# Layer 1's score banks get three of their 32 masks per unit from VectorE, in a two-layer graph attention kernel

### What does this kernel compute?

```
h = relu(layernorm(x))
q, k, v = projections of h, split into 8 heads
scores = q @ k.T / sqrt(32), masked where adj is 0
attn = softmax(scores);  o = (attn @ v) @ w_out + bias
layer 0: x = x + o + layernorm(o) * gamma + beta      (q, k, v without bias)
layer 1: x = x + o                                    (q, k, v with bias)
```

### Which lines change?

A third letter, V, stands for DVE. In layer 1's string (units 16 to 30; the last unit has a string of its own, untouched) tiles 9, 25 and 28 become V, and eight other letters change between S and T, so that PE lays 9 masks instead of 11, ACT 20 instead of 21 and DVE 3. In layer 0's string tiles 16 and 17 swap S and T. DVE's mask copy for tile n is issued two places ahead of that tile, behind the row maximum of its place, and waits for the exponential that empties the bank; PE waits for it on a semaphore of its own. Apart from that, fourteen places of other work are moved, most by one or two quarters; these hold in both layers. The diff whole:

```diff
@@ -46,37 +46,37 @@
 EPS = 1e-5
 CONSTS = 16 * 9
 QK_AT = ((2, 2), (2, 3), (3, 0), (3, 2), (3, 3), (4, 1), (4, 2), (4, 3))
-QK_HIGH_AT = ((3, 0), (3, 3), (4, 1), (5, 0))
-QK_LOW_AT = ((3, 0), (4, 0), (4, 2), (5, 1))
+QK_HIGH_AT = ((3, 0), (4, 0), (4, 1), (5, 0))
+QK_LOW_AT = ((3, 1), (4, 0), (4, 2), (5, 1))
 V_AT = ((5, 0), (5, 2), (5, 3), (6, 0))
 ODD_PV_AT = ((0, 1), (1, 0))
-EVEN_PV_AT = ((5, 1), (6, 2))
+EVEN_PV_AT = ((5, 2), (6, 2))
 SUMS_AT = (2, 0)
 LAST_HALF_AT = ((2, 1), (2, 2), (3, 0), (3, 3), (4, 3), (5, 3), (6, 3), (7, 3))
 LAST_RECIP_AT = (6, 1)
 LAST_SPREAD_AT = (5, 2)
 OUT_AT = ((6, 3), (7, 0), (7, 2), (7, 3))
 CENTRE_AT = ((6, 2), (7, 0), (7, 3), (7, 3))
-UNIT_AT = ((6, 0), (6, 0), (6, 0), (6, 0))
-SCALE_AT = ((6, 1), (6, 2))
+UNIT_AT = ((6, 0), (6, 0), (6, 0), (6, 1))
+SCALE_AT = ((6, 0), (6, 1))
 FINISH_AT = ((7, 0), (7, 2))
-ODD_EVICT_AT = (3, 0)
-EVEN_EVICT_AT = (7, 1)
-V_EVICT_AT = ((6, 0), (6, 1))
+ODD_EVICT_AT = (1, 3)
+EVEN_EVICT_AT = (7, 0)
+V_EVICT_AT = ((5, 2), (6, 1))
 SUMS_EVICT_AT = (2, 0)
 PROJECTION_AT = (7, 2)
 TURN_AT = ((0, 0), (1, 2))
 TURN_HIGH_AT = ((0, 1), (1, 2))
-TURN_LOW_AT = ((0, 1), (1, 3))
-ODD_MAX_AT = (0, 2)
-ODD_NEGATE_AT = (0, 2)
+TURN_LOW_AT = ((0, 3), (1, 3))
+ODD_MAX_AT = (0, 3)
+ODD_NEGATE_AT = (0, 3)
 EVEN_MAX_AT = (6, 2)
 EVEN_NEGATE_AT = (6, 2)
-RECIPROCALS_AT = (3, 2)
+RECIPROCALS_AT = (3, 1)
 NORMALISE_AT = ((5, 1), (6, 0))
 STATS_AT = ((2, 2), (2, 2))
 MOMENTS_AT = (3, 3)
-RESULT_STATS_AT = ((0, 2), (1, 2))
+RESULT_STATS_AT = ((0, 0), (1, 2))
 RESULT_MOMENTS_AT = (1, 3)
 V_BY_VECTOR = (0, 0)
 PV_BY_VECTOR = (0, 0)
@@ -84,7 +84,7 @@
 K_BANKS = 3
 
 
-LAID_BY = ('TSSSTSSSSTSTTSSTTSTSSSTSSTSTTTTT', 'SSSTSSSSSSTTSSTSTSTTSSSTSSTSSSTT', 'SSTTSTTSTTSTTSTTSTTSTTSTTSTTSTTT')
+LAID_BY = ('TSSSTSSSSTSTTSSTSTTSSSTSSTSTTTTT', 'STSTSSSSSVTSSSTSSTSTSTSSSVSSVSTT', 'SSTTSTTSTTSTTSTTSTTSTTSTTSTTSTTT')
 POOL_CONSTS = 8
 BIAS_AT = (1, 0)
 WARM_EARLY, WARM_LATE = 18, 14
@@ -134,14 +134,14 @@
 
 def laid_by(t, n):
 
-    return {"S": "scalar", "T": "tensor"}[pattern(t)[n]]
+    return {"S": "scalar", "T": "tensor", "V": "vector"}[pattern(t)[n]]
 
 
 def masks_laid(t, n):
 
-    first, layer = LAID_BY[0].count("S"), t.layer(0)
-    per = LAID_BY[layer].count("S")
-    return t.count(per, 0, layer * BATCH * (first - per) + pattern(t)[:n + 1].count("S"))
+    by, layer = pattern(t)[n], t.layer(0)
+    first, per = LAID_BY[0].count(by), LAID_BY[layer].count(by)
+    return t.count(per, 0, layer * BATCH * (first - per) + pattern(t)[:n + 1].count(by))
 
 
 def exp_before(t, n):
@@ -301,7 +301,7 @@
         max_turned, neg_max_done = sem("max_turned"), sem("neg_max_done")
         v_ready, v_done = sem("v_ready"), sem("v_done")
 
-        mask_laid = sem("mask_laid")
+        mask_laid, mask_set = sem("mask_laid"), sem("mask_set")
         score_k_ready, prob_done = sem("score_k_ready"), sem("prob_done")
         half_done, sum_done = sem("half_done"), sem("sum_done")
         late_half_done, late_sum_done = sem("late_half_done"), sem("late_sum_done")
@@ -726,6 +726,12 @@
                 nc.vector.tensor_scalar(neg_max[:], work[0][0:4 * TILES, 0:PARTS], -1.0 / S_SCALE, None,
                                         ALU.mult).then_inc(neg_max_done, 1)
 
+            def set_mask(t, n):
+
+                if laid_by(t, n) == "vector":
+                    need(dve, prob_done, exp_before(t, n))
+                    nc.vector.tensor_copy(score_k[n % K_BANKS][:], mask_k[:, n % TILES, :]).then_inc(mask_set, 1)
+
             def reciprocals(t):
 
                 need(dve, sums_turned, t.count(32, 0))
@@ -910,6 +916,11 @@
                         if t.has(1):
                             max_of(t, s, q)
                         evictions(nc.vector, t, s, q)
+                        n = 4 * s + q + 2
+                        if n < 32 and t.has(0):
+                            set_mask(t, n)
+                        if n >= 32 and t.has(1):
+                            set_mask(t.next(), n - 32)
                         if t.c <= LAST:
                             work_of(t, s, q)
                 if t.has(-1) and t.c <= LAST:
@@ -948,10 +959,11 @@
 
                     need(pe, max_placed[s // 4], t.count(16, 1))
                 bank = score_k[(4 * s + q) % K_BANKS]
-                laid = laid_by(t, 4 * s + q) == "scalar"
+                by = laid_by(t, 4 * s + q)
+                laid = by != "tensor"
                 if laid:
 
-                    need(pe, mask_laid, masks_laid(t, 4 * s + q))
+                    need(pe, mask_laid if by == "scalar" else mask_set, masks_laid(t, 4 * s + q))
                 else:
 
                     need(pe, prob_done, exp_before(t, 4 * s + q))
```

### What does the profiler show before the change?

One profiled execution on the slowest core, in us unless ns is written; L12 is line 12 of the kernel. 1 busy time (PEld: TensorE's weight loads), 2 busy tenths in 40 slices (PEclk: granted clock), 3 DMA queues, 4 the chain that ended last, 5 costly groups with the idle time before them and its releaser, 6 DMA issues.

```text
span 1355.5 us, 25133 instructions
## 1 busy us (share of the span) xinstructions
PE 1307.9 (96%) x7534; PEld 578.0 (43%) x7534; DVE 1124.3 (83%) x3029; ACT 1162.7 (86%) x2137; POOL 1138.8 (84%) x785
## 2 busy tenths in 40 slices
PE   6899999999999999999999999999999999999998
PEld 2334444444444444444444434444444444444433
DVE  4877898898898898898988887888887888887766
ACT  3398988888888898888889989999999999999884
POOL 5188799999999999999999998988888988888881
PEclk8799999999999999999999999999999999999999
DMA  5322233423333423334323344233333423333312
GB/s 178 86 62 67 70 85 98 111 77 86 92 84 106 109 56 97 88 95 110 91 73 99 97 116 110 71 92 98 87 98 110 108 69 94 101 85 84 94 49 63
DMA packets 103222, 123.50 MB, mean 91 GB/s; under 512 B 19376, under 2 KB 69552, under 8 KB 103088
## 3 DMA queue, kind: packets, MB, share of 16 engines
q1 hardware_dynamic: 103088, 121.91, 33.3%
HBM read 53.48 MB, written 17.29 MB: 52 GB/s over the span
## 4 chain that ended last, share of the span: by engine, by line
PE 76%; POOL 8%; DVE 6%; ACT 6%; issue 4%; DMA 0%; DVEq 0%; POOLq 0%; ACTq 0%
PE pv L985 16%; PE score_k L959 14%; PE score_q L969 13%; PE work L1020 11%; PE work L1050 6%; PE score_k L958 5%; PE work L998 4%; POOL half_sum L512 3%; PE work L1066 3%; ACT prob L655 3%; DVE unused L717 2%; POOL prob_sum L516 2%; DVE x_res L771 2%; PE work L1005 2%; ACT centred L615 1%
## 5 line engine op out<-in xcount | busy, mean ns | idle before, releaser
L717 DVE CUSTOM_DVE_ANT_0 unused<-score_q,mask_q 128x512 bf16<-128x512 f32 x1024 | 682.9, 685 | 181.5 <-PE score_q L969 178.8
L655 ACT ACTIVATE prob<-score_k 128x512 f32<-128x512 f32 x1024 | 588.4, 590 | 110.8 <-PE score_k L959 107.6
L512 POOL TENSOR_TENSOR half_sum<-prob 128x1024 f32<-128x1024 f32 x247 | 591.5, 2395 | 50.8 <-ACT prob L655 28.4
L959 PE MATMUL score_k<-stack 97*128 97x512 f16 x1024 | 391.8, 383 | 10.4 <-ACT score_k L624 10.2
L516 POOL TENSOR_TENSOR prob_sum<-half_sum 128x512 f32<-128x512 f32 x247 | 330.4, 1338 | 84.8 <-PE work L998 67.6
L969 PE MATMUL score_q<-stack 96*128 96x512 f16 x1024 | 391.9, 383 | 8.1 <-DVE row_max L717 4.8
L624 ACT ACTIVATE score_k<-mask_k 128x512 f32<-128x512 bf16 x598 | 357.1, 601 | 18.0
L985 PE MATMUL pv<-prob,v 128*32 128x512 f32 x2048 | 246.6, 599 | 0.0
L959 PEld LDWEIGHTS score_k<-stack 97*128 97x128 f16 x1024 | 99.8, 97 | 173.9 <-issue 82.8
L958 PE MATMUL score_k<-mask_k,ident_b 128*128 128x512 bf16 x426 | 162.8, 382 | 1.5 <-ACT prob L655 1.3
L969 PEld LDWEIGHTS score_q<-stack 96*128 96x128 f16 x1024 | 100.9, 99 | 128.5 <-DVE row_max L717 41.2
(11 more groups left out here) (120 smaller groups left out, 1470.5 us busy)
## 6 DMA issues: line engine op xcount, KB each, us to landing
stack<-qk_parts SPq DMA_DIRECT2D x384, 128.0 KB, 2.4
x_in<-x SPq DMA_DIRECT2D x32, 512.0 KB, 6.9
x_res<-x SPq DMA_DIRECT2D x32, 512.0 KB, 5.3
recip<-recip_rows SPq DMA_DIRECT2D x62, 256.0 KB
x<-x_res SPq DMA_DIRECT2D x16, 512.0 KB, 3.3
out<-x_res SPq DMA_DIRECT2D x15, 512.0 KB, 3.2
prob<-w_qkv SPq DMA_DIRECT2D x2, 768.0 KB, 7.5
prob<-adj SPq DMA_DIRECT2D x1, 1024.0 KB, 8.2
```

The costliest lines, as they stand in the source:

```text
L512: pool.tensor_tensor(half_sum[:], prob[:, h, 0:2, :], prob[:, h, 2:4, :], ALU.add).then_inc(half_done, 1)
L655: nc.scalar.activation(prob[:, s, q, :], score_k[(4 * s + q) % K_BANKS][:], ACT.Exp, scale=1.0 / (ROOT * S_SCALE)).then_inc(prob_done, 1)
L717: nc.vector.tensor_tensor_reduce(out=unused[:, q % 2, :], in0=score_q[q % 2][:], in1=mask_q[:, q, :], scale=1.0, scalar=-3.0e38, op0=ALU.a ...
L959: nc.tensor.matmul(bank[:], k_stack[t.parity(0)][0:STACK + 1, s, PARTS * q:PARTS * (q + 1)], q_stack[t.parity(0)][0:STACK + 1, s, :], star ...
```

### How fast was the old version?

| | |
|---|---|
| time, median of 3 runs | 1357.95 us (1356.88 to 1360.11) |
| the profiled execution, its own time | 1357.38 us |
| its span in the trace | 1355.5 us |
| PE busy | 1307.9 us, 96% |
| ACT busy | 1162.7 us, 86% |
| POOL busy | 1138.8 us, 84% |
| DVE busy | 1124.3 us, 83% |
| PE's share of the chain that ended last | 76% |
| mask matmuls by PE | 426 |
| mask copies by ACT | 598 |

### Did it help?

Change in run time: -0.51%.

| | before | after |
|---|---|---|
| median time, six runs of each kernel | 1356.47 us | 1350.62 us (1347.3 to 1351.49) |
| ratio | | 0.9949, 95% interval 0.9938 to 0.9959 |
| the profiled execution, its own time | 1357.38 us | 1351.31 us |
| its span | 1355.5 us | 1349.2 us |

The ratio with its interval is taken over all six runs of each kernel: 0.51% faster, some 6.9 us of 1357 (5.6 to 8.4 by the interval). The two medians alone are 5.85 us apart, 0.43%. The forecast, 1357.95 to 1352.0 us, was 0.44% faster.

What follows compares the result with a forecast made beforehand. The prediction took PE to bound the kernel in both layers. From 1357.95 us it took 6.3 us for PE and 0.5 for ACT's relief and gave back 0.8, forecasting 1352.0 us, range 1345.5 to 1358.5.

Steps and rivals of the forecast that it cites:

- PE bounds, and a mask matmul costs the distance between two starts: PE is busy 9.93 to 10.00 of every 10 us in layer 1; each mask matmul removed frees 0.21 us, not 0.38.
- The same gain in all 15 units of layer 1's string: Two mask matmuls fewer in each of layer 1's 15 units, 30 in all, free 6.3 us of PE.
- DVE's copies lie off the path since DVE waits 6.4 us per unit: Layer 1: three DVE copies, 2.1 us per unit, mostly fit in its 6.4 us of waiting for score_q before row maxima.
- The price given back for them, 0.8 us: Layer 1: 0.8 us added to the time for moments when DVE's copy or a delayed row maximum holds PE.
- ACT's relief worth 0.5 us: Layer 1: score matmuls' waits for ACT's mask copies shrink, at most 7 us over 15 units; 0.5 us counted.
- The moved extras set at zero: Moved work in 32 units may win or lose some tenths of a us in each; counted as zero.
- The way to the other side: DVE's exponential waits stall PE 0.6 us per layer 1 unit; extras cost layer 0 0.2 us each; about 1364 us; slower 0.12.
- the masks' term: Layer 1's masks gain 6.0 us in all: 6.3 of PE, 0.5 of ACT, 0.8 given back.

### Why was the prediction right, and where a step of it was not?

**PE bounds, and a mask matmul costs the distance between two starts: right.** The prediction priced a mask matmul at 0.21 us, the distance to the next start, and not at its duration of 0.38 us. The changed kernel with DVE's three masks given to PE took 39.71 us for an ordinary unit of layer 1 and not 39.06: 0.65 us for three, 0.217 us each. The new masks alone, without the moved places, shortened the unit from 39.65 to 39.17 us, 0.48 us, where two matmuls make 0.43 us. This is the main cause of the measured outcome: nine instead of eleven mask matmuls per unit on the engine that sets the pace, with another engine that can take them. With the old masks put back and the moved places kept, the kernel was 0.18% faster than before (ratio 0.9982) and not 0.51% (0.9949). The Trainium skill, page "TensorE: Matmul & The Clock Gate", section "Wait — 56ns, not 53.3ns?", gives 215.7 ns between the starts of matmuls with 512 columns at full clock; these runs agree.

**The same gain in all 15 units of layer 1's string: too large.** The prediction had 6.0 us from the masks in all (6.3 of PE, 0.5 of ACT, 0.8 given back). Measured as time, the masks brought 0.24% alone, some 3.3 us, and 0.33% on top of the places, some 4.5 us. By unit lengths in the trace, the ten ordinary units of layer 1 gained 5.99 us, 0.60 us each, of which 0.48 us are the masks' and 0.11 us the places'. The three units at the change of layer lost 1.31 us in the profiled execution. There DVE also finishes layer 0's units: a normalisation of 2.66 us and a gamma scaling of 1.75 us stood one behind the other, PE waited 1.97 us for the row maximum behind them, and the granted clock then fell to 0.50 for some us. That unit took 44.78 us. With DVE's three masks given to ACT the wait at the same place was 2.08 us, the clock stayed at 1.00 and the unit took 42.85 us, so some 1.9 us of it, more than the whole 1.31 us, go with the clock. Otherwise the place of the scaling only moves the waits about: with it put back the wait was 0.20 us, but there were waits of 0.80 and 1.40 us for mask copies behind it, and the kernel took 1350.7 us, a ratio of 0.9952 to the kernel before against 0.9949.

**DVE's copies lie off the path since DVE waits 6.4 us per unit: right as to the outcome, not enough as to the reason.** The 2.07 us of copies per unit cost an ordinary unit nothing that can be seen: two matmuls fewer brought their whole 0.43 us and a little more. The price given back for them, 0.8 us, was about right for the copies themselves: PE's matmuls waited for one in two cases, 1.0 us. But with each copy made twice the unit grew by 1.07 us and the kernel to 1364.78 us (ratio 1.0056), and PE waited for 33 of the 45 second copies at its weight loads, where it had waited for 5 of the single ones. DVE's waits for `score_q` before the change were some twelve a unit, of 0.5 us on average and 1.9 us at most, and such a sum says nothing of the place. What counts is when a copy ends against the matmul two places on, and most single copies were in time by less than the 0.72 us that a second one adds. One place was also misread: the third copy starts at 911.1 us in the unit that the prediction looked at, just behind its windows, which end at 910 us; DVE was busy for 7.51 of the next 10 us, so nothing came of it.

**ACT's relief worth 0.5 us: of the right size, and the limit behind it is real.** The masks' 0.48 us per unit less 0.43 us for two matmuls leaves 0.05 us, some 0.7 us in 15 units, as the most that one ACT copy less can have brought; no run has it alone. The 4.8 us that score matmuls waited for ACT's mask copies in ten units had already gone down to 1.2 us with the old masks and the moved places. With DVE's masks on ACT instead, 23 per unit, PE had its nine matmuls and yet the unit took 39.59 us and the kernel 1356.39 us; ACT was busy 95% of the time (285.57 of 300 us). At these places the masks that left PE could not have gone to ACT.

**The moved extras set at zero: wrong.** With the old masks in layer 1, the moved places and the swap of two letters in layer 0's string made the kernel faster by 0.18% (ratio 0.9982, interval 0.9973 to 0.999), 2.4 us. It is 0.06 us in a unit of layer 0 (41.24 to 41.18 us) and 0.11 us in one of layer 1 (39.65 to 39.54 us), where only the places act. That is less than the tenths of a us that the prediction thought possible in each unit, but all of one sign. In layer 0, between 150 and 600 us, ACT's exponentials waited 25.4 us for score matmuls where they had waited 45.7 us, and PE's weight loads 7.0 us for row maxima instead of 13.9 us. Which of the fourteen moves did it, and what the swap did, was not tried.

**The way to the other side: did not come.** It had DVE wait for an exponential before its copy, row maxima late by 0.6 us in each unit of layer 1, and 0.2 us lost in each unit of layer 0. The trace shows no wait of DVE before any of its 45 copies. Row maxima did come a little later: PE's weight loads waited 8.6 us in 300 us for them, 4.3 us before, but its matmuls hardly did, and the units grew shorter all the same. Layer 0 gained 0.06 us a unit. The one long wait for a row maximum, 1.97 us at the change of layer, had another source, the normalisation and the gamma scaling in a row.

So the forecast of -0.44% met the measured -0.51% by a right main mechanism and by luck in the sum: the masks' term was 1.5 to 2.7 us too large, and the term set at nothing was 2.4 us.

### What carries over to other kernels?

Price work taken from the bounding engine by the distance between starts, not by the duration in the row, and check that the engine that gets it has the time at that very place: here ACT, busy for 277.5 of 300 us, had none, while DVE had it for one copy and not for two. Idle time between short waits is not by itself a reserve; what counts is the slack before the moment at which the result is needed. Multiply a gain per unit only by the units that look alike, and read the length of each unit from an instruction that comes once in each.

### What did the runs show of the hardware?

In the changed kernel's profile TensorE's granted clock fell to half for some us after the 1.97 us stall. Windows of that run:

```profile
784.00:790.00 6.00, 4.04 (x30) 1.54 (x28) 6.00 (x8) 4.43 (x9) 5.84 (x5) 1.00 0.35 79
788.00:790.00 2.00, 0.04 (x1) 0.00 (x0) 2.00 (x4) 0.46 (x1) 1.92 (x3) 1.00 0.00 0
790.00:792.00 2.00, 1.43 (x6) 0.93 (x7) 2.00 (x6) 0.91 (x2) 1.84 (x4) 0.80 0.00 0
792.00:798.00 6.00, 5.78 (x14) 3.62 (x14) 4.64 (x10) 4.99 (x11) 5.70 (x4) 0.50 0.31 70
798.00:804.00 6.00, 6.00 (x37) 2.75 (x36) 3.73 (x11) 4.49 (x9) 5.64 (x4) 1.00 0.70 190
```

The number behind POOL's is the clock: 0.50, 1.2 of 2.4 GHz, from 792 to 798 us, and the timeline there has two 512-column matmuls starting at 794.36 and 794.79 us, 0.43 us apart instead of 0.22. PE had been busy for 0.04 us of the two us before 790, and waited again for 0.56 us before the matmul at 791.83. The Trainium skill, page "TensorE: Matmul & The Clock Gate", section "What's actually happening", has just these two levels for the clock, and this trace agrees, with 0.50 and 1.00 of full speed; the 0.80 is the mean of a window in which it fell.

A stall of this length did not always bring the fall. The kernel with DVE's masks given to ACT has the same stall, a little longer, and keeps the full clock:

```profile
789.72 0.39 PE L981 MATMUL score_q<-stack 96*128 96x512 f16 x1 [2.08 <-DVE row_max L717]
```

```profile
792.00:798.00 6.00, 5.24 (x25) 2.96 (x25) 5.88 (x14) 5.94 (x12) 5.70 (x4) 1.00 0.55 155
```

Its unit took 42.85 us (771.84 to 814.69), against 44.78 us in the changed kernel: the low clock cost some 1.9 us, by one profile of each, about as much again as the stall. The kernels with layer 1's old masks and with DVE's masks given to PE had a stall of 1.43 us there and kept the full clock too. So what decides whether the clock falls is not shown. Nor is whether it falls there in every execution of the changed kernel. Its six timed runs suggest that it does not: the three with a mean granted clock of 0.987 or 0.988, the profiled one among them, took 1351.26 to 1351.49 us, and the three with 0.989 to 0.991 took 1347.3 to 1349.97 us. That could also come from elsewhere, as the clock in the first 70 us differs from run to run as well.

The same product of f32 tensors on DVE, `heads_odd` by the reciprocals, took from 683 to 2660 ns in the changed kernel, and 686 to 2799 ns before. The one of 2.66 us at 785.01 us in the changed kernel's trace overlaps for 2.58 us with large tensor operations of POOL, while `heads_even` by the reciprocals at 780.98 us, of the same shape, overlaps with none of these and takes 0.68 us; DVE's mask copies, with one source, took 681 to 695 ns in all 45 cases. The Trainium skill, page "SBUF — State Buffer", section "Who interferes with whom", says that a DVE instruction with both inputs in SBUF contends with GpSimd's reads and one with a single such input (outside some modes) does not; the durations agree, and no run here took POOL's work away to test it. Where such an instruction stands, a place chosen for its shortest duration can be four times too tight.
